# Attention's first loads moved into the conditioning's last trip, keys and queries folded first, and the first expert pass's halves reordered

**Profiler page.** How to read it: one execution, slowest core, us unless ns; L and a number is a source line. 1 busy time by engine, 2 the same in 40 slices (tenths; PEclk the granted TensorE clock), 3 DMA queues, 4 the chain that set the end, 5 groups by cost and what they waited for, 6 DMA issues and landing times.

```text
span 2902.1 us, 50403 instructions
## 1 busy us (share of the span) xinstructions
PE 2763.2 (95%) x19668; PEld 1587.3 (55%) x19668; DVE 1917.4 (66%) x4193; ACT 1196.0 (41%) x2292; POOL 905.8 (31%) x918
## 2 busy tenths in 40 slices
PE   6999999986999999999996699999999999999998
PEld 3444444442555555555553466666666666666665
DVE  6666676664557667666767676677676767666763
ACT  6454444443433323332333444444444444444441
POOL 2555554443035445434544111111011111111100
PEclk9999999998999999999998799999999999999999
DMA  4001110001534435344433544444443444444431
GB/s 176 30 17 43 44 42 32 15 15 43 190 103 128 108 96 151 99 110 113 125 100 117 142 95 107 99 110 104 94 113 85 115 98 106 92 108 99 104 65 15
DMA packets 257244, 264.53 MB, mean 91 GB/s; under 512 B 198864, under 2 KB 199712, under 8 KB 252272
## 3 DMA queue, kind: packets, MB, share of 16 engines
q1 hardware_dynamic: 221072, 170.77, 22.0%
q0 software_dynamic: 26720, 73.76, 10.7%
q10 hardware_dynamic: 9216, 16.78, 1.5%
HBM read 175.24 MB, written 42.34 MB: 75 GB/s over the span
## 4 chain that ended last, share of the span: by engine, by line
PE 68%; DVE 3%; issue 1%; ACT 1%; DMA 1%; POOL 0%; SPq 0%; DVEq 0%; ACTq 0%; POOLq 0%
PE a_bank L88 24%; PE e_bank L2170 20%; PE e_bank L2124 19%; PE a_bank L1516 1%; PE a_bank L1532 1%; DVE s_w L1120 1%; DVE e_ys L2268 1%; PE a_bank L1576 0%; PE a_bank L1280 0%; PE a_bank L1551 0%; PE a_bank L1583 0%; ACT s_w L1106 0%; DVE s_w L1307 0%; DMA e_xs<-e_x_rows 0%; DMA s_w<-in_WkT_dram 0%
## 5 line engine op out<-in xcount | busy, mean ns | idle before, releaser
L2170 PE MATMUL e_bank<-s_w,e_hh 128*128 128x512 f16 x3072 | 725.5, 379 | 1.7 <-DVE e_ys L2268 1.3
L2124 PE MATMUL e_bank<-e_xs,s_w 128*128 128x256 f16 x5376 | 655.8, 274 | 37.5 <-DMA e_xs<-e_x_rows 31.6
L2124 PEld LDWEIGHTS e_bank<-e_xs,s_w 128*128 128x128 f16 x5376 | 527.5, 98 | 185.9 <-DMA e_xs<-e_x_rows 33.8
L2170 PEld LDWEIGHTS e_bank<-s_w,e_hh 128*128 128x128 f16 x3072 | 300.0, 98 | 284.9 <-DVE e_ys L2268 3.3
L88 PE MATMUL a_bank<-s_w 128*128 128x512 f16 x1536 | 341.6, 379 | 2.0 <-DVE s_w_sum_area L1711 2.0
L1141 POOL COPY s_take<-s_slot_sb 128x4 int32<-128x4 int32 x16 | 4.0, 248 | 866.4 <-DVE e_x_rows L2106 863.3
L88 PEld LDWEIGHTS a_bank<-s_w 128*128 128x128 f16 x1536 | 149.0, 98 | 169.6 <-issue 2.4
L2256 DVE CAST e_hh<-e_hf 128x512 f16<-128x512 f32 x256 | 108.7, 425 | 152.8 <-ACT e_hf L2224 89.1
L929 POOL TENSOR_TENSOR c_acc<-c_acc,c_lagged 128x448 f32<-128x448 f32 (+6 forms) x224 | 178.4, 797 | 61.2 <-DVE c_lagged L817 40.5
L2258 DVE TENSOR_TENSOR e_hh<-e_hf,e_hh 128x512 f16<-128x512 f32 x256 | 177.3, 693 | 8.8
L88 PE MATMUL a_bank<-s_stage,s_w 128*128 128x512 f16 x768 | 176.3, 379 | 0.0
(11 more groups left out here) (277 smaller groups left out, 4665.4 us busy)
## 6 DMA issues: line engine op xcount, KB each, us to landing
s_stage<-in_experts_dram SPq DMA_DIRECT2D x128, 512.0 KB, 4.3
c_xt_in<-in_x_t_dram SPq DMA_DIRECT2D x8, 1024.0 KB, 7.6
c_x_in<-in_x_dram SPq DMA_DIRECT2D x8, 1024.0 KB, 4.7
cond_t<-c_prod_h SPq DMA_DIRECT2D x8, 1024.0 KB, 3.9
s_w<-cond_t SPq DMA_DIRECT2D x32, 256.0 KB, 3.8
a_xr<-in_x_dram SPq DMA_DIRECT2D x32, 256.0 KB, 4.1
out_dram<-a_xo ACTq DMA_DIRECT2D x32, 256.0 KB, 2.1
tokens<-a_y ACTq DMA_DIRECT2D x32, 256.0 KB, 2.4
```

What stands on the lines that cost most here:

```text
L2124: last = pe.matmul(out, w1[:, j, a, c, w, :], xs[:, k, b, x, c, :], start=(start and n == 0), stop=(n == 5), skip_group_check=not start)
L2170: last = pe.matmul(bank[4 + q][:], hh[:, f % 4, a, q * P:q * P + P], w2[:, f, w, :], start=(f == 0 and i == 0), stop=(f == FC - 1 and i == 2))
```

**Timings so far.**

- median of three runs: 2904.96 us (2902.83 to 2905.34)
- profiled execution: 2904.06 us, span 2902.1 us
- PE busy: 2763.2 us (95%)
- DVE busy: 1917.4 us (66%)
- ACT busy: 1196.0 us (41%)
- POOL busy: 905.8 us (31%)
- DMA: 264.53 MB, mean 91 GB/s

**Computes.**

```python
x = x + attn(cond(x))      # cond: causal EMA, gates, 32 decaying states, GELU, layer norm
x = x + ffn(cond2(x, language_ids))

def attn(x, W_qkv, RF, W_out, b_out):          # 16 heads of 64, 64 random features
    q, k, v = split(x @ W_qkv)
    phi_q, phi_k = relu(q @ RF[h]), relu(k @ RF[h])
    kv = einsum('bhnr,bhnd->bhrd', phi_k, v)
    out = (phi_q @ kv) / (phi_q @ phi_k.sum(2) + 1e-6)
    return out @ W_out + b_out

def ffn(x, router_w, w1, w2, bias):            # 8 experts, top 2, at most 512 tokens per expert and choice
    w, experts = top_k(softmax(xf @ router_w), 2)
    for k in range(2):                         # tokens in order of index, the rest dropped
        out += w[:, k] * dispatch(xf, experts[:, k], lambda xe, e: gelu(xe @ w1[e]) @ w2[e])
    return out + bias
```

**Patch.** The tiles w2, xg, y and xr are allocated before the conditioning, which uses them for x_h and xt_in, x_in, sig, and prod_h. In the conditioning's last trips SyncE loads three of the four weight pieces to be folded, then the first trip's rows of cond_t and RF. The wait for the last store of cond_t moves behind the barrier. Attention folds keys and queries first; value pieces are split between the first query products, two chunks to each. In the expert start the first gathers read their indices straight from the slot table, the blocks B11 and B21 are split before any sum is formed, the sums T1 and T2 come before T3 and T4, and the gathers of the second pass wait until the seventh transposed block of the first has landed.

```diff
-        xt_in = sb("xt_in", [P, 2, CH, GT])
-        x_in = sb("x_in", [P, G, E])
-        x_h = sb("x_h", [P, 2, CH, 2, GT], F16)
+        xt_in = handover.second.bitcast(F32).rearrange("p (d c t) -> p d c t", d=2, c=CH)
+        x_in = handover.xg
+        x_h = handover.first.rearrange("p (d c h t) -> p d c h t", d=2, c=CH, h=2)
...
-        sig = sb("sig", [P, 2, GT])
+        sig = handover.y
...
-        prod_h = sb("prod_h", [P, CH, 2, GT], F16)
+        prod_f32 = handover.xr[:].rearrange("p q n -> p (q n)")
+        prod_h = prod_f32.bitcast(F16).rearrange("p (a h t) -> p a h t", a=CH, h=2)
...
+            if i == LAST:
+                wait(pool, gated_done, LAST, CH)
+                pool.memset(handover.rf_bd, 0.0).then_inc(handover.rf_zero.sem, 1)
...
+                    if i == LAST:
+                        wait(sp, gated_done, LAST, CH)
+                        wait(sp, x_lo, LAST, 1)
+                        for n in range(2):
+                            handover.load_weights(sp, n, WkT, WqT)
+                        wait(sp, ctx_mm, LAST, G)
+                        handover.load_weights(sp, 2, WkT, WqT)
                     if i >= 1:
                         wait(sp, z_lo, i - 1, CH)
                         sp.dma_start(cond_t[i - 1], z_h).then_inc(z_out.sem, 16)
+                wait(sp, z_out, 1)
+                wait(sp, soma_mm, LAST - 1, CH)
+                for b in range(G):
+                    sp.dma_start(handover.ct[:, 0, b], cond_t[0][:, b]).then_inc(handover.ct_in[b].sem, 16)
+                handover.load_rf(sp, RF)
                 wait(sp, z_lo, LAST, CH)
                 sp.dma_start(cond_t[LAST], z_h).then_inc(z_out.sem, 16)
-                wait(sp, z_out, TRIPS)
...
+        self.w2 = sb("w2", [P, FC, 2, E], F16)
+        self.xg = sb("xg", [P, G, E])
+        self.y = sb("y", [P, 2, E])
+        self.xr = sb("xr", [P, G, E])
+        flat = self.w2[:].rearrange("p f h n -> p (f h n)")
+        self.half = FC * E
+        self.first, self.second = flat[:, 0:self.half], flat[:, self.half:2 * self.half]
+        self.rf_bd = self.y[:].rearrange("p a e -> p (a e)").rearrange("p (h c) -> p h c", h=8)
+        self.rf_zero, self.rf_in, self.z_out = sem("rf_zero"), sem("rf_in"), sem("z_out", 1, 16)
+        self.wt_in = [sem(f"wt_in{i}") for i in range(3)]
+        self.ct_in = [sem(f"ct_in{i}", 1, 16) for i in range(G)]
+        self.ct = self.first.rearrange("p (d b c h t) -> p d b c h t", d=2, b=G, c=CH, h=2)
+    def weights(self, WkT, WqT):
+        second = self.second.bitcast(F32)
+        return ((second[:, 0:4 * E], WkT[:, 0:4, :]), (second[:, 4 * E:8 * E], WkT[:, 4:8, :]),
+                (self.xg[:].rearrange("p q n -> p (q n)"), WqT[:, 0:4, :]))
+    def load_weights(self, sp, i, WkT, WqT):
+        dst, piece = self.weights(WkT, WqT)[i]
+        sp.dma_start(dst.rearrange("p (c n) -> p c n", c=4), piece).then_inc(self.wt_in[i].sem, 16)
+    def load_rf(self, sp, RF):
+        sp.wait_ge(self.rf_zero.sem, 1)
+        sp.dma_start(self.rf_bd[0:64, :, 0:64], RF[:, 0:8, :]).then_inc(self.rf_in.sem, 16)
+        sp.dma_start(self.rf_bd[64:P, :, 64:P], RF[:, 8:16, :]).then_inc(self.rf_in.sem, 16)
...
+    def first_gathers(self, pool, tokens):
+        table = self.slot_sb[:].rearrange("p q k e w -> p (q k e w)")
+        size = 4 * EXPERTS
+        for q in range(G):
+            pool.indirect_dma_start(out=self.xg[:, q, :], out_offset=None, in_=tokens,
+                                    in_offset=bass.IndirectOffsetOnAxis(table[:, size * q:size * q + 1], 0)).then_inc(self.x_in[q].sem, 16)
...
-    pieces = [(WkT, wk, 0, phq_flat), (WkT, wk, 4, phq_flat[:, 4 * E:8 * E]), (WqT, wq, 0, o_flat),
-              (Wv, wv, 0, arow_flat), (WqT, wq, 4, ot_flat), (Wv, wv, 1, v_stage),
-              (Wo, wo, 0, o_flat), (Wo, wo, 1, ot_flat)]
-    folds = [0, 1, 2, 4]
-    wt_in = [sem(f"wt_in{i}") for i in range(8)]
+    pieces = [(WkT, wk, 0, phq_flat), (WkT, wk, 4, phq_flat[:, 4 * E:8 * E]), (WqT, wq, 0, o_flat), (WqT, wq, 4, ot_flat),
+              (Wv, wv, 0, arow_flat), (Wv, wv, 1, v_stage), (Wo, wo, 0, o_flat), (Wo, wo, 1, ot_flat)]
+    FOLDS = 4
+    wt_in = [*handover.wt_in, *(sem(f"wt_in{i}") for i in range(3, 8))]
...
+    def fold_bank(n):
+        return bank[n if n < 8 else 2 + (n - 8) % 6]
     def fold(pe):
-        pe.wait_ge(rf_in.sem, 32)
-        n = 0
-        for i in folds:
-            pe.wait_ge(wt_in[i].sem, 16)
-            for c in range(CH):
-                if n >= 8:
-                    pe.wait_ge(fold_lo.sem, CH * folds[n // 4 - 2] + c + 1)
-                for q in range(4):
-                    last = pe.matmul(bank[n % 8][:, q * P:q * P + P], stage_of(pieces[i][3])[:, q, c * P:c * P + P],
-                                     rf_bd[:, pieces[i][2] + q, :], start=True, stop=True)
-                last.then_inc(fold_mm.sem, 1)
-                n += 1
+        pe.wait_ge(handover.rf_in.sem, 32)
+        for n in range(FOLDS * CH):
+            i, c = n // CH, n % CH
+            if c == 0:
+                pe.wait_ge(wt_in[i].sem, 16)
+            if n >= 8:
+                pe.wait_ge(fold_lo.sem, n - 5)
+            for q in range(4):
+                last = pe.matmul(fold_bank(n)[:, q * P:q * P + P], stage_of(pieces[i][3])[:, q, c * P:c * P + P],
+                                 rf_bd[:, pieces[i][2] + q, :], start=True, stop=True)
+            last.then_inc(fold_mm.sem, 1)
...
     def setup_sync(sp):
-        sp.wait_ge(z0.sem, 1)
-        for dst, src in rf_loads:
-            sp.dma_start(dst, src).then_inc(rf_in.sem, 16)
-        load_piece(sp, 0)
+        load_piece(sp, 3)
         for dst, src in loads_a:
             sp.dma_start(dst, src).then_inc(in_a.sem, 16)
-        for i in range(1, 6):
+        for i in (4, 5):
             load_piece(sp, i)
+        wait(sp, handover.z_out, TRIPS)
...
     def setup_pool(pool):
-        pool.memset(rf_bd, 0.0).then_inc(z0.sem, 1)
...
     def setup_scalar(act):
-        for i in range(6):
+        for i in range(FOLDS):
             piece_hi(act, i)
-        act.wait_ge(z0.sem, 4)
+        act.wait_ge(z0.sem, 3)
     def setup_vector(dve):
+        for i in range(FOLDS):
+            piece_lo(dve, i)
         dve.wait_ge(in_a.sem, 16 * len(loads_a))
...
-        for i in range(6):
-            piece_lo(dve, i)
...
         if heavy:
-            if g == 0:
-                load_ct(0)
-            else:
+            if g >= 1:
...
-            pe.wait_ge(fold_lo.sem, 3 * CH if i < 2 else 6 * CH)
+            pe.wait_ge(fold_lo.sem, 2 * CH if i < 2 else 6 * CH)
...
-            pe.wait_ge(fold_lo.sem, 5 * CH)
+            pe.wait_ge(fold_lo.sem, 4 * CH)
...
-                    piece_hi(act, 6 + i // CH, (i % CH,))
+                    piece_hi(act, FOLDS + 2 * i // CH, (2 * i % CH, 2 * i % CH + 1))
...
-                    piece_lo(dve, 6 + i // CH, (i % CH,))
+                    piece_lo(dve, FOLDS + 2 * i // CH, (2 * i % CH, 2 * i % CH + 1))
...
-        start.gathers(pool, tokens, 0, 0, 0)
+        start.first_gathers(pool, tokens)
...
-    pre = sb("pre", [P, 2, E])
+    pre = handover.y
...
-    ys = sb("ys", [P, Q, E])
+    ys = handover.xr
...
+    def one_sum(dve, p, n, a, b):
+        for block in (a, b):
+            if block in (B11, B21, B12, B22):
+                block_gathered(dve, p, block)
+            else:
+                wait(dve, x_sums, p, block - T1 + 1)
+        dve.tensor_tensor(x_block(n), x_block(a), x_block(b), ALU.subtract).then_inc(x_sums.sem, 1)
...
         wait(pool, x_lo, p - 1, 7)
+        if isinstance(p, int) and p == 1:
+            wait(pool, xs_in[6], 0, 1)
...
     def vector_program(dve):
-        x_first_sums(dve, 0)
-        x_second_sums(dve, 0)
-        for n in range(7):
+        for n in (0, 1):
             x_lo_half(dve, 0, 0, n)
+        one_sum(dve, 0, T1, B12, B11)
+        one_sum(dve, 0, T2, B22, T1)
+        x_lo_half(dve, 0, 0, 2)
+        x_lo_half(dve, 0, 0, 3)
+        x_lo_half(dve, 0, 0, 4)
+        one_sum(dve, 0, T3, B22, B12)
+        one_sum(dve, 0, T4, B21, T2)
+        x_lo_half(dve, 0, 0, 5)
+        x_lo_half(dve, 0, 0, 6)
         run(dve, vector_pass)
```

More of the change, by code:

```diff
@@ L136, in cond_phase @@
 def cond_phase(nc, table, x, x_t, tau_ctx, tau, Wg, bg, Wn1, bn1, Wn2, bn2, blend_t, Wsoma, bsoma,
-               Wtemp, btemp, Wout, gamma, beta, cond_t):
+               Wtemp, btemp, Wout, gamma, beta, cond_t, handover, WkT, WqT, RF):
     _, AT = constant_tables()
@@ L206, in cond_phase @@
         zn = soma
-        z_h = prod_h[:].rearrange("p a h t -> p (a h t)").rearrange("p (b c h t) -> p b c h t", b=G, c=CH, h=2)
+        z_h = prod_f32.bitcast(F16).rearrange("p (b c h t) -> p b c h t", b=G, c=CH, h=2)
         first_col = AT["n_ctx"][0]
@@ L225, in cond_phase @@
         lag_rows, lag_hi, lag_lo = sem("lag_rows"), sem("lag_hi"), sem("lag_lo")
```

(89 more changed lines are left out.)

**After the run.** Run time went down by 0.7%.

The changed kernel takes 2884.46 us (median of four runs, 2882.23 to 2885.90) beside 2905.15 us (2902.83 to 2905.89) for the kernel before: 20.7 us less, ratio 0.993 with a 95% interval of 0.9916 to 0.9943. The forecast was 2882 us.

A forecast was written before the change was run, and what follows sets the result against it. TensorE was taken as the bound almost everywhere, but idle at the two joints between phases. From 2904.96 us, 15.8 us for the first joint and 7 us for the second came off: 2882 us, range 2876 to 2891.

The forecast's parts named there:

- The first joint: Between conditioning and attention, where TensorE idles before the fold: 15.8 us less forecast, 11 to 18 allowed.
- the start of the fold: End of conditioning: with the store's wait behind the barrier and loads done earlier, the fold starts at about 715.3, removing 13.9 us.
- a fold as long as before: Start of attention: the fold keeps its 17.0 us, still starting at the lower clock with VectorE's halves following it.
- the 1.96 us wait ahead of the query products: Start of attention, behind the first key products: VectorE was behind with the value halves; this 1.96 us wait should go.
- The fourth weight piece: Fold's last weight load, 1 MB: with far less sharing the queues, it should land before the fold needs it.
- The second joint: Start of the first expert pass: two transposes ahead of the sums bring the last block 7 us earlier, between 4 and 9.
- The hold of the next gathers: Expert start: next gathers no longer run beside the last ones; counted within the 7 us, no size of its own.
- The index copy: Expert start, before the first gathers: dropping the copy was counted within the 7 us, no size of its own.
- The early transposes beside the gathers: Expert start: they hold up gathers, part of the slower case, 2907 us if all its effects cost 25 us; slower 0.02.

**Why the forecast held, and which steps of it missed.**

The kernel went from 2905.15 to 2884.46 us; 2882 us was forecast, within 2876 to 2891. The main cause is that TensorE no longer stands idle between conditioning and attention for the loads of RF and the first key weights: with these loads alone put back behind the barrier the fold started 12.83 us behind the last store's issue instead of 1.86, and the kernel took 2894.06 us.

- **The first joint, 15.8 us forecast.** Measured from the conditioning's last transposes to the first query products it was 46.85 us before and 30.92 after, 15.9 less. The terms held too: 13.9 us forecast for the start of the fold (TensorE's product of weights and random features) and 13.87 measured; a fold as long as before (16.98 and 17.04 us); the 1.96 us wait ahead of the query products gone. The 13.9 us left 1.9 us between the last store's issue and the fold, for which the forecast gave no row; 1.86 were measured, so this part was well guessed and not derived. The fourth weight piece, which might have come late, landed 6.0 us after its issue at 716.71 us, and the fold reached it only at 730.37. The store wait is the smaller part, 3.5 us: with it alone put back the fold started 5.37 us behind the store's issue. The eight 1 MB stores landed a median 3.9 us after their issue, and GpSimd left the barrier 5.17 us after the last one's issue. The Trainium skill says in "DMA: Bandwidth & Descriptors", section "Anatomy of one DMA — SWDGE (gpsimd) path", that the semaphore of a transfer issued by GpSimd fires only when its last byte is confirmed in the target memory. This store was issued by SyncE, and the trace agrees for it as far as the times go: the barrier waited out the landing. The 1.96 us depend on VectorE's queue: with the value halves back in the setup the wait was 2.82 us.
- **What the forecast left out: 1.4 us given back within the attention.** The last product with the output weights took 6.14 us before and 7.46 after. In steps of 2 us from its start the granted clock was 0.59, 1.00 and 1.00 before, and 0.50, 0.50 and 0.92 after. It took 6.82 to 7.43 us in all six variants. The work is the same; it met the lower clock for longer, while the same product one trip earlier met it for less (6.27 us before, 5.35 after). That the clock's rises and falls met other work because the work had shifted is the likely reading; no run tested it. Up to the load of the slot table, from which the gathers of the first expert pass take their row numbers, 14.5 us remained.
- **The second joint, 7 us forecast for the last block and for the time alike: this step failed.** The part on the block held: all transposed blocks had landed 25.30 us behind the slot load, where before the sixth of the seven products still waited for its block until 32.48 us. That time follows the block did not hold: the second group of seven products (the second pair) started 5.6 us sooner, and 5.5 us were left at the end of the span. Behind the sixth product the blocks no longer set the pace. There TensorE waits 3.35 us in the changed kernel, ahead of the last of the seven products, for one sum on VectorE, which stands in its queue behind the splits of the activations and of the next pair's weights. Before, a 4.38 us wait for a transposed block had hidden that queue. With this sum moved ahead of the splits the wait fell to 0.61 us, the last product started 2.9 us sooner, and the kernel took 2881.12 us. The forecast took one wait away and did not ask what ends second.
- **The hold of the next gathers, taken as part of the gain: worth nothing.** The gathers of the second pass wait until the first pass's seventh block has landed. Without this wait the kernel took 2883.20 us, and the second pair began 30.81 us behind the slot load instead of 30.94. With the old order of the halves and sums, and the index copy, as well it began 35.64 us behind it. The order does the work.
- **The index copy, counted in as well: worth nothing.** The copy took 0.40 us, but the first gather starts 2.56 us behind the slot load without it and 2.58 with it (2.62 in the kernel before).
- **The early transposes beside the gathers**, named as the way to a slower kernel, cost something small. The first product comes 5.98 us behind the first transpose instead of 3.29, and 5.60 to 5.96 in the variants that keep the new order. The first sum starts 14.00 to 14.36 us behind the slot load in these six kernels, against 13.93 and 14.02 with the old order, 0.4 us at most. That the gathers beside the transposes cause this was not tested apart. The 7.9 us by which the transposes start sooner pay for it.

The expert start's changes are worth 4 to 5.5 us in all: with all of them undone the second pair began 35.64 us behind the slot load, it was 4.0 us more from there to the end, and the kernel took 2889.97 us.

**What to carry to other kernels.**

At a joint between phases, list the waits in the order in which they end and read the second one too: where a transfer that comes early uncovers a queue that was hidden behind it, the gain stops there. Look first for loads whose target is free before the barrier: here they were worth more than the wait for the store in front of it (11.0 against 3.5 us), and each is shown by undoing it alone. Compare positions from a common mark in the traces: the spans of two single executions were off by 1.6 us here before the changed code was reached.

**What the runs showed of the hardware that was not expected.**

TensorE's clock had come up to 2.4 GHz (granted 0.91 in the window) when the changed kernel's 3.35 us pause followed the sixth product, and it fell back to 1.2 GHz (0.66, then 0.50), so that the next pair's 30 matmuls took 5.36 us. In the variant that paused 0.61 us and then 2.58 us the granted clock stayed at 1.00, and the same 30 matmuls took 3.44 us: 1.9 of its 3.4 us came from the clock. In the four other variants with the new order the pause was 3.36 us, and these matmuls took 5.23 to 5.41 us. The Trainium skill, "TensorE: Matmul & The Clock Gate", section "Part 1: The HAM clock gate (the "warmup" mystery)", says that the gate follows how busy the engine has lately been and has only these two levels; both traces agree, with 0.50 and 1.00 as the lowest and highest window.

A gather whose indices come straight from a table that a transfer has just written did not start sooner than one whose indices GpSimd had copied first: it started 2.56 us behind the table's load against 2.58 and 2.62 with the copy. GpSimd's idle time grew from 3.10 us before the copy to 3.75 us before the gather.
